# Narrow cross attention: values mixed for two or three key tiles at once, with three score banks

### Which function is being tuned?

```python
def _L0_xattn_ref(q, k, v, w_q, b_q, w_k, b_k, w_v, b_v, w_0, b_0):
    ...
    H, dk = (NUM_HEADS, D_K)          # 16, 8
    qh = split_heads(q @ w_q + b_q)
    kh = split_heads(k @ w_k + b_k)
    vh = split_heads(v @ w_v + b_v)
    scores = jnp.einsum('bhsd,bhtd->bhst', qh, kh) / np.sqrt(dk).astype(jnp.float32)
    dists = jax.nn.softmax(scores, axis=-1)
    attn = jnp.einsum('bhst,bhtd->bhsd', dists, vh)
    attn = attn.reshape(B, -1, D_MODEL)
    return attn @ w_0 + b_0
...
x = x + _L0_xattn_ref(_layernorm(x, axis=-1), ctx_1024, ctx_1024, ...)
```

### Which lines change?

Scores get three banks in place of two: bank 6 joins the ring, and the turned mix and the mix share bank 7. The turned maxima of both halves of a quad go in one group of four products into the slot of the score ring that falls between the 22nd and 23rd score product of a quad, and one copy on each of VectorE and ScalarE takes them from there. The exponentials of all 13 tiles of a quad keep a buffer each (before: 4). The values are mixed in six groups a quad: tiles 0 and 1 after the scores of tile 4, then pairs after tiles 6, 8 and 10, three after tile 12, and the last two after tile 1 of the next quad. The copy of the mix on ScalarE moves behind the exponentials of tile 2 (before: tile 1), and the turn of it ahead of the scores of tile 3 (before: after those and the mix of tile 2).

```diff
-SCORE_RING = 2
-PROBS_RING = 4
+SCORE_RING = 3
+PROBS_RING = KT
+SHIFT_SLOT = 22
+
+MIXED_AT = {4: (0, 1), 6: (2, 3), 8: (4, 5), 10: (6, 7), 12: (8, 9, 10)}
+MIXED_NEXT = (11, 12)
...
-        side = ps[:, 6 * BANK:6 * BANK + 2 * P]
+        side = ps[:, 7 * BANK + 2 * P:8 * BANK]
...
+        def slot_of(i):
+
+            return i if i < SHIFT_SLOT else i + 1
+
+        shift_ps = score[SHIFT_SLOT % SCORE_RING]
...
                 if t == 0:
                     wait(pe, mix_copied, n)
+                    wait(pe, mix_divided, n)
...
                 for t in range(KT):
+                    if t == 3 and not (isinstance(b, int) and n == 0):
+                        turn(n - 1)
...
-                        wait(pe, exp_done, n * STEPS + i - SCORE_RING + 1)
+                        before = slot_of(i) - SCORE_RING
+                        if before == SHIFT_SLOT:
+                            if not is_last(b, j, 1):
+                                pe.wait_ge(upper_copied, n + 2)
+                                pe.wait_ge(lower_copied, n + 2)
+                        else:
+
+                            done = before - (before > SHIFT_SLOT) + 1 if before >= 0 else before + 1
+                            wait(pe, exp_done, n * STEPS + done)
...
-                    if t >= LAG:
-                        mix_tile(n, j, t - LAG)
-                    elif not (isinstance(b, int) and n == 0):
-                        mix_tile(n - 1, (j - 1) % QUADS, KT - LAG + t)
-                    if t == 2 and not (isinstance(b, int) and n == 0):
-                        turn(n - 1)
-                    if t == 4 and not is_last(b, j, 1):
-                        wait(pe, mix_divided, n)
-                        rows_at(2 * n + 2, 0)
-                    if t == 10 and not is_last(b, j, 1):
-                        pe.wait_ge(upper_copied, 2 * n + 3)
-                        pe.wait_ge(lower_copied, 2 * n + 3)
-                        rows_at(2 * n + 3, 1)
...
+                    if t == 1 and not (isinstance(b, int) and n == 0):
+                        for old in MIXED_NEXT:
+                            mix_tile(n - 1, (j - 1) % QUADS, old)
+                    if 2 * t + 2 == SHIFT_SLOT and not is_last(b, j, 1):
+                        pe.wait_ge(exp_done, n * STEPS + SHIFT_SLOT - SCORE_RING + 1)
+                        rows_at(n + 1)
+                    for ready in MIXED_AT.get(t, ()):
+                        mix_tile(n, j, ready)
...
-                    if t == 1 and not (isinstance(b, int) and n == 0):
+                    if t == 2 and not (isinstance(b, int) and n == 0):
                         copy_mix(n - 1)
...
+                    if c == 4 and not (isinstance(b, int) and n == 0):
+                        divide(n - 1, b if j else b - 1, (j - 1) % QUADS)
                     if c < 8 and not is_last(b, j, 1):
                         chunk(2 * n + 3, 1, c)
...
-                    if c == 8 and not is_last(b, j, 1):
-                        copy_upper(2 * n + 2, (j + 1) % QUADS, 0)
...
-                    if c == 14 and not is_last(b, j, 1):
-                        copy_upper(2 * n + 3, (j + 1) % QUADS, 1)
+                    if c == 13 and not is_last(b, j, 1):
+                        copy_upper(n + 1, (j + 1) % QUADS)
```

More of the change, by code:

```diff
@@ L1386, in stream @@
                         if t == 0:
-                            pe.wait_ge(upper_copied, n * 2 + r + 1)
-                            pe.wait_ge(lower_copied, n * 2 + r + 1)
-                        wait(pe, exp_done, n * STEPS + i - SCORE_RING + 1)
+                            pe.wait_ge(upper_copied, n + 1)
+                            pe.wait_ge(lower_copied, n + 1)
+                        before = slot_of(i) - SCORE_RING
[6 more added lines that the diff above has]
+                            wait(pe, exp_done, n * STEPS + done)
                         rows_ = P if t < KT - 1 else TAIL
-                        pe.matmul(score[i % SCORE_RING][0:rows_, :], kstack[j][:, r, t * P:t * P + rows_], qstack[j][:, :, r, :],
+                        pe.matmul(score[slot_of(i) % SCORE_RING][0:rows_, :], kstack[j][:, r, t * P:t * P + rows_], qstack[j][:, :, r, :],
                                   start=True, stop=True).then_inc(score_ready, 1)
@@ L1402, in stream, with rows_at @@
                             taken += 1
-                    if t >= LAG:
-                        mix_tile(n, j, t - LAG)
-                    elif not (isinstance(b, int) and n == 0):
-                        mix_tile(n - 1, (j - 1) % QUADS, KT - LAG + t)
-                    if t == 2 and not (isinstance(b, int) and n == 0):
-                        turn(n - 1)
-                    if t == 4 and not is_last(b, j, 1):
-                        wait(pe, mix_divided, n)
-                        rows_at(2 * n + 2, 0)
-                    if t == 10 and not is_last(b, j, 1):
-                        pe.wait_ge(upper_copied, 2 * n + 3)
-                        pe.wait_ge(lower_copied, 2 * n + 3)
-                        rows_at(2 * n + 3, 1)
[L1417 to L1420, removed]
+                    if t == 1 and not (isinstance(b, int) and n == 0):
[6 more added lines that the diff above has]
+                        mix_tile(n, j, ready)
+            def rows_at(n):
+                pe.wait_ge(lows_ready, 2 * n + 2)
+                for r in range(2):
+                    for q in range(2):
+                        c = (2 * r + q) * P
+                        ins = pe.matmul(shift_ps[:, c:c + P], lows[r][:, q, :], g.identb[:, :], start=True, stop=True)
                 ins.then_inc(rows_product, 1)
@@ L1428, in _ @@
                 chunk(1, 0, 1, c)
-            rows_at(0, 0)
             first_loads(0, 1)
@@ L1432, in _ @@
                 chunk(2, 1, 0, c)
-            pe.wait_ge(upper_copied, 1)
-            pe.wait_ge(lower_copied, 1)
-            rows_at(1, 1)
+            rows_at(0)
             walk(pe, stream)
-            for t in range(KT - LAG, KT):
+            for t in MIXED_NEXT:
                 mix_tile(QN - 1, QUADS - 1, t)
@@ L1442, in _, with copy_lower @@
         def _(act):
[L1443 to L1446, removed]
+            def copy_lower(n, j):
+                act.wait_ge(rows_product, n + 1)
+                act.activation(qstack[j][64:64 + SHIFT_ROWS, 1, :, :].rearrange("p r n -> p (r n)"),
+                               shift_ps[64:64 + SHIFT_ROWS, :], ACT.Copy).then_inc(lower_copied, 1)
             def copy_mix(n):
@@ L1461, in stream @@
                             wait(act, tile_mixed, n * KT + t - PROBS_RING + 1)
-                        act.activation(probsT[(j * KT + t) % PROBS_RING][0:rows_, r, :], score[i % SCORE_RING][0:rows_, :], ACT.Exp)\
+                        act.activation(probsT[(j * KT + t) % PROBS_RING][0:rows_, r, :], score[slot_of(i) % SCORE_RING][0:rows_, :], ACT.Exp)\
                             .then_inc(exp_done, 1)
-                    if t == 1 and not (isinstance(b, int) and n == 0):
+                    if t == 2 and not (isinstance(b, int) and n == 0):
                         copy_mix(n - 1)
[L1466 to L1472, removed]
+                    if 2 * t + 2 == SHIFT_SLOT and not is_last(b, j, 1):
+                        copy_lower(n + 1, (j + 1) % QUADS)
+            copy_lower(0, 0)
             walk(act, stream)
@@ L1487, in _, with maxima @@
             dve.wait_ge(lows_cleared, 2)
-            def maxima(m, parity, steps=range(5)):
+            def maxima(m, parity, n, steps=range(5)):
                 low = lows[parity]
@@ L1507, in maxima @@
                     if step == 1:
-                        wait(dve, rows_product, m - 1)
+                        wait(dve, rows_product, n)
                         dve.tensor_scalar(part(0), pk, -1.0, None, ALU.mult).then_inc(max_step, 1)
@@ L1516, in maxima, with copy_upper @@
                         dve.tensor_tensor(part(2), rs, part(1), ALU.subtract).then_inc(lows_ready, 1)
-            def copy_upper(m, j, r):
-                dve.wait_ge(rows_product, m + 1)
-                dve.tensor_copy(qstack[j][0:SHIFT_ROWS, 0, r, :], side[0:SHIFT_ROWS, :]).then_inc(upper_copied, 1)
+            def copy_upper(n, j):
+                dve.wait_ge(rows_product, n + 1)
+                dve.tensor_copy(qstack[j][0:SHIFT_ROWS, 0, :, :].rearrange("p r n -> p (r n)"),
+                                shift_ps[0:SHIFT_ROWS, :]).then_inc(upper_copied, 1)
             def divide(n, b, j):
@@ L1539, in stream @@
                         chunk(2 * n + 4, 0, c - 8)
-                    if c == 4 and not (isinstance(b, int) and n == 0):
-                        divide(n - 1, b if j else b - 1, (j - 1) % QUADS)
-                    if c == 8 and not is_last(b, j, 1):
-                        copy_upper(2 * n + 2, (j + 1) % QUADS, 0)
                     if 7 <= c < 12 and not is_last(b, j, 1):
-                        maxima(2 * n + 3, 1, (c - 7,))
```

(18 more changed lines are left out.)

### What does the profiler show before the change?

One profiled execution on the slowest core, in us unless ns is written; L12 is line 12 of the kernel. 1 busy time (PEld: TensorE's weight loads), 2 busy tenths in 40 slices (PEclk: granted clock), 3 DMA queues, 4 the chain that ended last, 5 costly groups with the idle time before them and its releaser, 6 DMA issues. The chain is left out here.

```text
span 3587.3 us, 64463 instructions
## 1 busy us (share of the span) xinstructions
PE 3119.1 (87%) x20932; PEld 2282.1 (64%) x20932; DVE 2404.7 (67%) x4335; ACT 2003.5 (56%) x4271; POOL 449.6 (13%) x560
## 2 busy tenths in 40 slices
PE   4459999999558877886689999999999999999995
PEld 1333333333225534553579999999989999999995
DVE  5558888888146655664367777777767777777775
ACT  3226777777336645662255565555556556565563
POOL 0230000000023303320011011111101101011010
PEclk8779999999769898998789999999999999999997
DMA  0262111111400000000100000000000000000000
GB/s 15 75 235 55 46 45 48 48 46 41 25 16 1 0 22 1 0 6 3 34 19 0 10 0 10 1 0 10 0 10 1 0 10 0 1 0 1 1 0 14
DMA packets 149030, 76.42 MB, mean 21 GB/s; under 512 B 101026, under 2 KB 139580, under 8 KB 148860
## 3 DMA queue, kind: packets, MB, share of 16 engines
q1 hardware_dynamic: 148860, 74.36, 8.2%
HBM read 52.77 MB, written 21.17 MB: 21 GB/s over the span
## 5 line engine op out<-in xcount | busy, mean ns | idle before, releaser
L892 DVE TENSOR_TENSOR L_xattn_heads_plo<-banks,L_xattn_heads_phi 128x512 fp32r<-128x512 f32 (+1 forms) x1024 | 555.2, 584 | 325.0 <-ACT L_xattn_heads_phi L829 324.3
L829 ACT ACTIVATE L_xattn_heads_phi<-banks 128x512 fp32r<-128x512 f32 (+1 forms) x1024 | 470.4, 519 | 282.5 <-PE banks L723 282.0
L1484 DVE TENSOR_REDUCE L_xattn_heads_peaks<-banks 128x1 f32<-128x802 f32 x512 | 502.3, 989 | 90.7 <-PE banks L1354 82.6
L905 DVE TENSOR_REDUCE L_xattn_heads_peak<-banks 128x1 f32<-128x1024 f32 (+1 forms) x512 | 482.7, 982 | 106.2 <-PE banks L705 101.1
L1462 ACT ACTIVATE L_xattn_heads_probsT<-banks 128x512 f32<-128x512 f32 (+1 forms) x832 | 458.1, 595 | 156.1 <-PE banks L1392 141.1
L748 PE MATMUL banks<-L_xattn_heads_phi,L_xattn_heads_khi 128*128 128x256 f32 (+1 forms) x1664 | 509.0, 306 | 0.0
L853 ACT ACTIVATE L_xattn_heads_probs<-banks,L_xattn_heads_shift 128x1024 f32<-128x1024 f32 (+1 forms) x512 | 472.4, 936 | 34.7 <-DVE L_xattn_heads_shift L913 34.0
L723 PE MATMUL banks<-ident,L_xattn_heads_probs 128*128 128x128 f32 (+1 forms) x3328 | 476.6, 275 | 2.8 <-DVE L_xattn_heads_plo L892 2.8
L750 PE MATMUL banks<-L_xattn_heads_phi,L_xattn_heads_klo 128*128 128x256 f32 (+1 forms) x1664 | 468.3, 281 | 0.0
L749 PE MATMUL banks<-L_xattn_heads_plo,L_xattn_heads_khi 128*128 128x256 f32 (+1 forms) x1664 | 467.9, 281 | 0.0
L703 PE MATMUL banks<-L_xattn_heads_chi,L_xattn_heads_qhi 128*128 128x512 f32 (+1 forms) x1024 | 367.2, 359 | 18.9 <-DVE L_xattn_heads_clo L898 11.3
(11 more groups left out here) (375 smaller groups left out, 4635.0 us busy)
## 6 DMA issues: line engine op xcount, KB each, us to landing
L_xattn_keys<-L_xattn_kv_parts SPq DMA_DIRECT2D x24, 400.2 KB, 5.6
L_xattn_kstack<-L_xattn_keys SPq DMA_DIRECT2D x64, 150.1 KB
L_xattn_values<-L_xattn_kv_values SPq DMA_DIRECT2D x8, 936.0 KB, 7.3
L_xattn_values<-L_xattn_values SPq DMA_DIRECT2D x32, 234.0 KB
L_xattn_kstack<-L_xattn_keys SPq DMA_DIRECT2D x64, 100.1 KB
L_xattn_context_raw<-in_ctx_dram SPq DMA_DIRECT2D x8, 768.0 KB
L_xattn_heads_raw<-in_ctx_dram SPq DMA_DIRECT2D x8, 768.0 KB
L_xattn_kstack<-L_xattn_keys SPq DMA_DIRECT2D x64, 50.0 KB
```

Source lines behind the costliest of these rows:

```text
L829: act.activation(turned_into(phi, k, q, j), turned_group(turned[j], j), ACT.Copy)\
L892: dve.tensor_tensor(turned_into(plo, k, q, j), turned_group(turned[j], j), turned_into(phi, k, q, j), ALU.subtract).then_inc(plo_ready, 1)
L905: ins = dve.tensor_reduce(peak[:, q, i:i + 1], score[:, c0:c1], AX.X, ALU.max)
L1484: dve.tensor_reduce(peaks[parity][:, 2 * q + i, c % 2:c % 2 + 1], half[c % 2][:, :, 0:WINDOW_KEYS], AX.XY, ALU.max).then_inc(chunk_taken, 1)
```

### How fast was the old version?

| | |
|---|---|
| time, median of 3 runs | 3587.77 us (3571.11 to 3588.91) |
| the profiled execution: time, span | 3589.0 us, 3587.3 us |
| TensorE busy over the span | 3119.1 us (87%) |
| VectorE busy over the span | 2404.7 us (67%) |
| ScalarE busy over the span | 2003.5 us (56%) |
| stage of the change, 282 to 936 us: TensorE, VectorE, ScalarE busy | 641.35, 534.72, 493.27 us of 654.00 |
| granted TensorE clock in that stage | 0.99 |

### Did it help?

Run time stayed within half a per cent, down by 0.41%.

| | before | after |
|---|---|---|
| median of 20 runs | 3585.24 us (3571.11 to 3592.92) | 3570.46 us (3560.46 to 3580.79) |
| ratio after to before | | 0.9959, 95% interval 0.9948 to 0.9970 |
| profiled span | 3587.3 us | 3566.1 us |
| TensorE, VectorE, ScalarE busy | 3119.1, 2404.7, 2003.5 us | 3074.4, 2387.9, 1973.7 us |

The change made the kernel 14.8 us (0.4%) faster. In the profile after, TensorE's lines answer to the earlier trace rows as follows; the first fence is the timeline of one quad (start us, us, engine, operation), cut to the two places where TensorE now waits and to the three mixes at its end.

The account below looks back on a forecast made before the run. TensorE was taken as the bound, busy all 20.12 us of a quad; 1.4 us saved less 0.8 and 0.3 of waits gave 0.3 us a quad, about 10 us over 32 quads: 3578 us, 8 times in 10 between 3546 and 3600.

Parts of the forecast that it names:

- Fewer passages of TensorE between score products and mixes: On TensorE, thirteen passages in and out of mixes a quad become six, 0.20 us each: 1.4 us a quad saved.
- TensorE's wait at the turn of the mix: Turn right behind tile 2's scores, its copy behind their exponentials: some 0.8 us of idle TensorE a quad expected.
- The waits of the second chunks in tiles 6 and 10 for VectorE's maximum: TensorE sooner reaches the half bank whose maximum still takes 0.99 us: 0 to 0.3 us each, say 0.3 together.
- The sum: Over a quad, passages saved less the two kinds of wait: 1.4 - 0.8 - 0.3 = 0.3 us, 32 quads, about 10 us.
- The third score bank by itself gives little: In the steady tile, the added score bank was to gain little, since that tile doesn't wait for ScalarE.

### Why was the prediction right, and where it was not?

The forecast was 3578 us against 3585 measured beside it before, and the time after was 3570 us: the direction was right, and the time lies in the range. In part that is luck. The forecast counted on 10 us from mixes done in groups, which are worth 5.1 us in the traces, and the larger half of the gain came from a cause that it did not have.

- **The main cause: the stall at the five passes of ScalarE's loop is gone, 12.9 us of the 18.0 us by which the stage's quads got shorter.** From the first copy of the mix to the last but one, the kernel before takes 614.2 us and the changed one 596.2. In the kernel before, ScalarE stood idle for 2.1 to 2.4 us at each of the five passes back to the start of its loop over the sequences, beside three packets of the instruction queue, and TensorE and VectorE waited behind it; at two passes TensorE's granted clock then fell to 0.50 for 3.4 us, which cost about 3 of the 12.9 us. The change made ScalarE's program a little shorter, the loop came to lie elsewhere in its code, and packets and stall were gone. Moving the loop alone, by 40 instructions of satisfied waits ahead of it in the kernel before, took the same stretch to 601.3 us and made the kernel 11.5 us faster (ratio 0.9963, 0.9951 to 0.9974); the whole change brought 14.8 us (0.9959, 0.9948 to 0.9970). The forecast looked at one quad in the middle of a sequence and multiplied by 32; the passes were in the trace, as ScalarE's waits for "issue" and as quads of 22 us among quads of 20.1, and the forecast took up neither.
- **Fewer passages of TensorE between score products and mixes, forecast as 7 x 0.20 = 1.4 us a quad: right.** With a score product again between any two mixes, the changed kernel's quads grew from 19.93 to 20.93 us while two waits of 0.26 us disappeared: 1.5 us.
- **TensorE's wait at the turn of the mix, for ScalarE's copy, forecast as some 0.8 us a quad: right, 0.79 us in the trace.** It is not all to be had: with the copy of the mix moved one tile earlier the wait was gone, but quads fell by 0.33 us only, to 19.60, and the kernel to 3557.5 us; 0.46 us came back as waits for the half banks that VectorE reads.
- **The waits of the second chunks in tiles 6 and 10 for VectorE's maximum, forecast as 0 to 0.3 us each, "say 0.3 together": mis-sized.** They are 0.26 us each, 0.52 a quad.
- **The sum, 0.3 us a quad and 10 us in all: too high for what it summed.** 1.5 - 0.79 - 0.52 = 0.2 us a quad; steady quads went from 20.11 to 19.93 us. Between the kernel before with its loop moved, 601.3 us, and the changed kernel, 596.2, lie the 5.1 us that the new order is worth where nothing stalls. The timed runs of those two (0.9963 and 0.9959) agree with a small difference but can't resolve it.
- **"The third score bank by itself gives little": nothing against it in the steady tile, but it was not tried alone, and at the passes the new order counts.** With single mixes and three banks a quad took 0.8 us more than before, the wait at the turn. With ScalarE's loop put back to its old place and length, the changed kernel had its packets and ScalarE's stall again, but lost only 0.8 to 1.05 us at each pass where the kernel before lost about 2 and twice a fall of the clock besides; it took 3576.9 us, 0.32% less than before. How much of that is the bank's and how much the three mixes just ahead of the pass was not separated.

The gains don't simply add. With the stall left in, the new order took 13.2 us off the stretch from the first copy to the last but one (614.2 to 601.0), about as much as moving the loop alone, 12.9; both together took 18.0. So of the 12.9 us, 4.7 needed the loop to lie elsewhere, and the other 8.2 either of the two would have brought, 3 of them by the clock that didn't fall. In the changed kernel it was the code's place, since no stall was left to hide.

### What carries over to other kernels?

Before a forecast multiplies one iteration by their number, lay all iterations side by side: those at a loop's jump back can carry a cost that no steady tile shows, and a change that only alters an engine's number of instructions can add or remove it. A gain without a cause in the change's own terms is best tried by padding: satisfied waits that move a loop's code, in the old kernel and in the new one. And where work is bunched on the bounding engine, price the waits that the others' tempo then sets (here 1.3 us of the 1.5 us that bunching saved), and expect a removed wait to come back in part at the next buffer.

### What did the runs show of the hardware?

Forty more instructions made a kernel faster: the place of a ScalarE loop of 286 instructions decided whether each jump back brought three packets on the instruction queue (0.02 MB) and 2.1 to 2.4 us of idle ScalarE, or none. The profile named that wait "issue" at four of the five passes and a mix at the fifth; in the changed kernel with the loop put back, it put all five down to a score product, which at one pass had been done for about a microsecond. Where two kernels' profiles differ in the packets of the instruction queue, 89 before and 64 after over the whole program, that is the first sign to follow. The price of such a stall can go beyond the wait: behind two of the five, TensorE's granted clock was 0.50 for 3.4 us, and about 1.5 us more were lost each time.
